# A new order of the tasks in a two-sequence attention and feed-forward kernel

## The edit

Another order of the same tasks.

Only the text ORDER changes, nearly everywhere in it: 1107 tasks before and 1107 after, in another order, with other banks, and some on another engine. In the causal block VectorE copies four causal outputs before and one after (causal_copy_o_v), and one and two rows of maxima (causal_copy_max_v). In the two local layers the tasks on VectorE change so: rope_add_v from 6 to 10, scale_v from 7 to 9, weigh_v from 11 to 13, copy_q_v from 3 to 6, copy_k_v from 1 to 2, copy_o_v from 7 to 9, copy_p_v from 17 to 16; their twins on GpSimd and ScalarE change by the same number the other way. Of the 159 lines on either side these are the start, the lines with some of the moved tasks, and the end:

```diff
 ORDER = """
-causal_variance:0:0:0 causal_x_turn:0:0:0:s0 causal_center:0:0:0:s1 causal_copy_x:0:0:0 causal_copy_w:0:0:0
-causal_project:0:0:0:s2 causal_x_turn:0:0:1:s3 masks:0:0:0 causal_variance:0:0:1 causal_seed:0:0:1 causal_rstd:0:0:1
-causal_copy_x:0:0:1 causal_seed:0:0:0 causal_rstd:0:0:0 causal_project:1:0:0:s0 causal_add_bias:0:0:0 causal_add_bias:1:0:0
-causal_rope_cos:1:0:0 causal_project:1:0:1:s1 causal_project:0:0:1:s3 causal_rope_sin:1:0:0 causal_rope_add:1:0:0
-causal_pack:1:0:0 causal_copy_v:0:0:0 causal_rope_cos:0:0:0 causal_rope_sin:0:0:0 causal_rope_add:0:0:0 causal_q_turn:0:0:0:s2
-causal_pack:0:0:0 causal_add_bias:0:0:1 causal_add_bias:1:0:1 causal_rope_cos:1:0:1 causal_k_turn:0:0:0:s0 causal_rope_cos:0:0:1
-causal_q_turn:2:0:0:s3 causal_rope_sin:1:0:1 causal_copy_q:0:0:0 causal_copy_k:0:0:0 causal_q_turn:1:0:0:s2 causal_rope_sin:0:0:1
-causal_rope_add:0:0:1 causal_rope_add:1:0:1 causal_scores:6:0:0:pa causal_copy_q:2:0:0 causal_scores:7:0:0:pb split_high:0:0:0
...
-causal_copy_o_v:0:0:0 causal_select:12:0:0 causal_select:16:0:0 causal_values:4:0:0:s0 causal_scores_t:17:0:0:s3
...
-limit:0:0:0 rope:3:0:0 causal_select:37:0:1 rope_add_v:4:0:0 seed:0:0:0 causal_values:13:0:1 causal_values:15:0:1 newton:0:0:0
...
-project_qk:3:1:1:pa copy_k:1:1:0 turn_q:3:1:0:s1 square:3:1:1 copy_q:3:1:0 turn_k:3:1:0:s3 rope_add:2:1:1 rope_add:3:1:1
...
-square_sums:3:1:1 rope:3:1:1 limit:0:1:1 seed:0:1:1 scores:1:1:0:pb project_v:0:1:1:s2 rope_add:4:1:1 copy_v:0:1:1 shift_v:0:1:1
-shift_v:0:1:0 scores:0:1:0:pa row_max:1:1:0 exp:2:1:0 newton:0:1:1 scale_v:2:1:1 scale_v:3:1:1 row_max:0:1:0 rope_add:5:1:1
-rope_add:6:1:1 scale:4:1:1 scale:1:1:1 rope_add:7:1:1 turn_q:1:1:1:s3 turn_q:2:1:1:s0 turn_k:1:1:1:s1 exp:3:1:0 copy_q:1:1:1
...
-carry:0:1:1 last_variance:1:0:0 product:0:1:1 last_seed:1:0:0 down:0:1:1:pa gelu:1:1:1 gelu:2:1:1 last_rstd:0:0:0 hidden:2:1:1:s2
-product:1:1:1 last_rstd:1:0:0 down:1:1:1 product:2:1:1 last_down:0:1:1 last_variance:0:0:1 last_down:1:1:1 last_seed:0:0:1
-last_variance:1:0:1 last_seed:1:0:1 last_finish:0:0:0 last_rstd:0:0:1 last_rstd:1:0:1 last_finish:0:0:1 last_finish:1:0:0
-last_store:0:0:1 last_store:1:0:0 last_finish:1:0:1 last_store:0:0:0 last_store:1:0:1
+causal_x_turn:0:0:0:s0 causal_variance:0:0:0 masks:0:0:0 causal_center:0:0:0:s1 causal_seed:0:0:0 causal_copy_w:0:0:0
+causal_copy_x:0:0:0 causal_project:0:0:0:s2 causal_variance:0:0:1 causal_x_turn:0:0:1:s3 causal_seed:0:0:1 causal_rstd:0:0:1
+causal_project:1:0:0:s1 causal_copy_x:0:0:1 causal_rstd:0:0:0 causal_add_bias:0:0:0 causal_project:1:0:1:s0 causal_add_bias:1:0:0
+causal_rope_sin:0:0:0 causal_rope_cos:0:0:0 causal_copy_v:0:0:0 causal_rope_add:0:0:0 causal_rope_cos:1:0:0 causal_add_bias:1:0:1
+causal_pack:0:0:0 causal_rope_sin:1:0:0 causal_k_turn:0:0:0:s3 causal_rope_add:1:0:0 causal_pack:1:0:0 causal_project:0:0:1:s2
+causal_copy_k:0:0:0 causal_q_turn:0:0:0:s1 causal_add_bias:0:0:1 causal_rope_sin:1:0:1 causal_q_turn:3:0:0:s0
+causal_rope_cos:0:0:1 causal_copy_q:0:0:0 causal_rope_cos:1:0:1 causal_scores:7:0:0:pa causal_q_turn:1:0:0:s2
+causal_rope_add:1:0:1 causal_q_turn:2:0:0:s3 causal_row_max:7:0:0 causal_copy_q:1:0:0 split_high:0:0:0 causal_pack:1:0:1
...
+causal_values:5:0:0 split_low:0:0:0 causal_exp:23:0:0 causal_exp:20:0:0 causal_values:7:0:0 causal_copy_o:0:0:0
...
+causal_values:14:0:1 newton:0:0:0 causal_select:37:0:1 causal_values:13:0:1 rope_add_v:6:0:0 scale:4:0:0 causal_o_turn:1:0:1:s0
...
+copy_v:0:1:1 rope_add_v:4:1:1 seed:0:1:1 turn_k:1:1:0:s0 rope_add_v:3:1:1 copy_k:3:1:0 project_v:1:1:1:s1 newton:0:1:1
+copy_k:1:1:0 copy_v:1:1:1 scores:1:1:0:pa scale_v:0:1:1 scale:2:1:1 rope:3:1:1 turn_q:0:1:1:s3 scale:1:1:1 turn_q:1:1:1:s0
+scale:4:1:1 copy_q:1:1:1 row_max:1:1:0 scores:0:1:0:pb copy_q:0:1:1 scale:5:1:1 copy_v:2:1:1 scale_v:3:1:1 exp:2:1:0 shift_v:0:1:1
...
+copy_q_v:2:1:1 exp:0:1:0 invert:1:1:0 scores:3:1:0:pa rope_add_v:6:1:1 weigh:2:1:0 copy_k_v:2:1:1 copy_k:1:1:1 copy_k_v:0:1:1
...
+down:0:1:1:pb gelu:1:1:1 gelu:2:1:1 product:1:1:1 hidden:2:1:1:s2 last_rstd:1:0:0 down:1:1:1 product:2:1:1 last_down:0:1:1
+last_variance:0:0:1 last_down:1:1:1 last_variance:1:0:1 last_seed:0:0:1 last_rstd:0:0:1 last_seed:1:0:1 last_finish:0:0:0
+last_rstd:1:0:1 last_store:0:0:0 last_finish:0:0:1 last_finish:1:0:0 last_store:0:0:1 last_finish:1:0:1 last_store:1:0:0
+last_store:1:0:1
 """
```

More of the change, by code:

```diff
@@ L93 @@
[L93 to L102, removed]
@@ L187 @@
-weigh:2:0:0 weigh:3:0:0 p_turn:3:0:0:s3 square:3:0:1 rope:2:0:1 shift_v:0:0:0 values:0:0:0:s1 rope_add:3:0:1 rope_add:2:0:1
-square_sums:3:0:1 p_turn:2:0:0:s2 copy_o:0:0:0 scores:2:0:0:pb copy_p:3:0:0 copy_p:2:0:0 limit:0:0:1 values:1:0:0:s1 seed:0:0:1
-newton:0:0:1 copy_v:3:0:1 row_max:2:0:0 out:0:0:0:s3 rope:3:0:1 rope_add:4:0:1 scale_v:2:0:1 copy_o:1:0:0 rope_add:5:0:1 exp:4:0:0
-scale:5:0:1 exp:5:0:0 rope_add_v:7:0:1 scale:1:0:1 scale:4:0:1 turn_k:2:0:1:s2 out:1:0:0 turn_k:0:0:1:s0 turn_q:2:0:1:s1
@@ L191 @@
-copy_q:2:0:1 copy_k:0:0:1 scores:3:0:0:pa copy_k:2:0:1 rope_add_v:6:0:1 invert:2:0:0 scale_v:6:0:1 turn_q:1:0:1:s1 copy_q:1:0:1
-scale:3:0:1 scale:0:0:1 turn_q:0:0:1:s0 row_max:3:0:0 weigh_v:5:0:0 scale:7:0:1 weigh:4:0:0 copy_q:0:0:1 turn_k:3:0:1:s2
-copy_k:3:0:1 turn_k:1:0:1:s1 copy_k:1:0:1 turn_q:3:0:1:s0 p_turn:4:0:0:s2 ground:0:0:1 p_turn:5:0:0:s1 copy_p_v:4:0:0
-copy_p_v:5:0:0 copy_q:3:0:1 shift_v:0:0:1 exp:6:0:0 scores:0:0:1:pb values:2:0:0:s0 row_max:0:0:1 exp:7:0:0 exp:0:0:1 invert:3:0:0
@@ L221 @@
-turn_k:0:1:1:s2 exp:0:1:0 scale:7:1:1 scale:0:1:1 invert:1:1:0 weigh_v:2:1:0 scores:3:1:0:pb p_turn:2:1:0:s3 copy_q_v:2:1:1
-weigh_v:3:1:0 copy_k:1:1:1 copy_p_v:2:1:0 turn_k:3:1:1:s0 exp:1:1:0 p_turn:3:1:0:s1 turn_q:0:1:1:s3 scale:6:1:1 row_max:3:1:0
-copy_k_v:0:1:1 copy_p:3:1:0 invert:0:1:0 scores:2:1:0:pa copy_k:3:1:1 scale:5:1:1 turn_k:2:1:1:s1 exp:6:1:0 turn_q:3:1:1:s0
-copy_k:2:1:1 exp:7:1:0 weigh:0:1:0 p_turn:0:1:0:s2 values:1:1:0:s1 copy_q_v:0:1:1 row_max:2:1:0 weigh:1:1:0 p_turn:1:1:0:s3
@@ L230 @@
-out:2:1:0 p_turn:1:1:1:s1 copy_o:3:1:0 out:3:1:0 p_turn:2:1:1:s0 p_turn:3:1:1:s3 copy_p_v:1:1:1 exp:5:1:1 residual:0:1:0
-invert:2:1:1 weigh:4:1:1 copy_p:2:1:1 scores:3:1:1:pa values:0:1:1:s1 copy_o:0:1:1 row_max:3:1:1 copy_p_v:3:1:1 stat_turn:0:1:0:s0
-weigh:5:1:1 p_turn:5:1:1:s2 p_turn:4:1:1:s1 exp:6:1:1 copy_p_v:5:1:1 out:0:1:1:s3 copy_p:4:1:1 variance:0:1:0 exp:7:1:1
-invert:3:1:1 values:1:1:1:s2 weigh:6:1:1 copy_o:1:1:1 weigh_v:7:1:1 values:2:1:1:s1 copy_o_v:2:1:1 out:1:1:1 rstd_seed:0:1:0
@@ L234 @@
-rstd:0:1:0 p_turn:7:1:1:s0 p_turn:6:1:1:s2 copy_p_v:7:1:1 copy_p_v:6:1:1 rstd_turn:0:1:0:s1 normalise:0:1:0 out:2:1:1 carry:0:1:0
-values:3:1:1:s0 copy_o_v:3:1:1 gate:2:1:0:s2 out:3:1:1 gate:0:1:0:s1 gate:1:1:0:s0 residual:0:1:1 gelu:0:1:0 gelu:2:1:0 gelu:1:1:0
-stat_turn:0:1:1:s3 variance:0:1:1 rstd_seed:0:1:1 hidden:0:1:0:s1 product:0:1:0 hidden:1:1:0:s2 hidden:2:1:0:s0 rstd:0:1:1
-product:1:1:0 product:2:1:0 down:0:1:0:pb rstd_turn:0:1:1:s3 normalise:0:1:1 down:1:1:0 gate:0:1:1:s1 last_down:0:1:0
@@ new lines @@
+causal_row_max:8:0:0 causal_scores:3:0:0:pb causal_q_turn:1:0:1:s2 causal_rope_sin:0:0:1 causal_scores:9:0:0:pa
+causal_row_max:3:0:0 causal_q_turn:3:0:1:s0 causal_row_max:9:0:0 causal_scores:2:0:0:pb causal_q_turn:0:0:1:s3
+causal_rope_add:0:0:1 causal_row_max:2:0:0 causal_scores:1:0:0:pa causal_copy_q:0:0:1 causal_copy_q:3:0:1 causal_pack:0:0:1
+causal_copy_q:2:0:1 causal_scores:0:0:0:pb causal_copy_q:1:0:1 causal_row_max:1:0:0 causal_k_turn:0:0:1:s3 causal_row_max:0:0:0
+causal_scores:14:0:0:pa causal_copy_k:0:0:1 causal_max_turn:0:0:0:s0 causal_row_max:14:0:0 causal_scores:12:0:0:pb
@@ new lines @@
+causal_scores_t:0:0:0:s2 causal_exp:9:0:0 causal_scores:15:0:0:pb causal_exp:4:0:0 causal_scores:13:0:0:pa causal_select:9:0:0
+causal_row_max:15:0:0 causal_exp:0:0:0 ffn_shift:0:1:0:s1 causal_select:0:0:0 causal_row_max:13:0:0 causal_select:1:0:0
+causal_select:4:0:0 causal_scores_t:8:0:0:s3 causal_scores:4:0:0:pb ffn_gain:0:1:0 causal_select:3:0:0 causal_exp:8:0:0
+causal_select:5:0:0 causal_exp:7:0:0 causal_max_turn:1:0:0:s2 causal_row_max:4:0:0 causal_select:8:0:0 causal_values:0:0:0:s3
+causal_copy_max:1:0:0 causal_select:7:0:0 tables:0:1:0 causal_scores_t:10:0:0:s1 causal_scores:5:0:0:pa causal_exp:10:0:0
@@ new lines @@
+causal_scores_t:24:0:0:s3 causal_select:26:0:0 causal_scores:13:0:1:pb causal_exp:24:0:0 causal_select:23:0:0
+causal_max_turn:3:0:0:s1 causal_exp:29:0:0 causal_select:22:0:0 causal_row_max:13:0:1 causal_scores_t:25:0:0:s3 causal_exp:28:0:0
+causal_values:8:0:0:s0 causal_select:29:0:0 causal_exp:25:0:0 causal_select:28:0:0 causal_copy_max_v:3:0:0 causal_scores:6:0:1:pa
+causal_select:24:0:0 causal_scores:2:0:1:pb causal_row_max:6:0:1 causal_scores_t:31:0:0:s2 causal_row_max:2:0:1
+causal_scores_t:32:0:0:s3 causal_scores:1:0:1:pa causal_exp:32:0:0 causal_exp:31:0:0 causal_o_turn:1:0:0:s1 causal_select:31:0:0
@@ new lines @@
+causal_row_max:1:0:1 causal_select:25:0:0 causal_scores_t:30:0:0:s3 causal_scores_t:27:0:0:s2 causal_exp:30:0:0
```

(84 more changed lines are left out.)

153 lines of the change are left out of this document (42 added, 111 removed).

## What the kernel has to compute

```python
x = x + _layernorm(_L0_attn_ref(_layernorm(x), Wq, bq, Wk, bk, Wv, bv, Wo, bo))   # x: (16, 512, 128)
x = x + _layernorm(_L0_ffn_ref(_layernorm(x), wqkv, q_scale, ..., b2))

def _L0_attn_ref(...):
    q, k = _rope(q), _rope(k)
    scores = jnp.where(causal, jnp.einsum('bhtd,bhsd->bhts', q, k) / scale, -jnp.inf)
    return (softmax(scores) @ v) @ Wo + bo

def _layer(x, ...):                       # twice (DEPTH = 2)
    q, k, v = split(shift_token(x) @ wqkv)
    q, k = l2norm(q) * qs, l2norm(k) * ksc
    q, k = rotary_xpos(q, k)
    x = x + local_attention(q, k, v) @ wo
    h = normalised(shift_token(x)) * lg + lb
    a, g = split(h @ w1 + b1)
    return x + (a * gelu(g)) @ w2 + b2
```

## Where the time went without the edit

| what | value |
|---|---|
| time, median of 3 runs | 319.76 us (319.56 to 320.44) |
| time of the profiled execution | 319.85 us |
| its span, slowest core | 318.1 us (cores: 316.3 to 318.1) |
| busy share of the span | TensorE 87%, VectorE 84%, ScalarE 61%, GpSimd 44% |
| chain that ended last | TensorE 41%, VectorE 38%, issue 8%, ScalarE 6%, GpSimd 1% |

### One profiled run, no edit

How to read it: one execution, slowest core, us unless ns; L and a number is a source line. 1 busy time by engine, 2 the same in 40 slices (tenths; PEclk the granted TensorE clock), 3 DMA queues, 4 the chain that set the end, 5 groups by cost and what they waited for, 6 DMA issues and landing times.

```text
span 318.1 us, 6700 instructions; the slowest of 8 cores (316.3 to 318.1 us)
## 1 busy us (share of the span) xinstructions
...
## 2 busy tenths in 40 slices
...
DMA packets 4832, 9.88 MB, mean 31 GB/s; under 512 B 704, under 2 KB 3520, under 8 KB 4544
## 3 DMA queue, kind: packets, MB, share of 16 engines
...
## 4 chain that ended last, share of the span: by engine, by line
PE 41%; DVE 38%; issue 8%; ACT 6%; POOL 1%; DVEq 0%; ACTq 0%; POOLq 0%
DVE causal_own L924 6%; PE psum L1217 4%; PE psum L1367 4%; DVE local_own L1006 4%; PE psum L1345 4%; PE psum L1376 4%; PE psum L1355 4%; PE psum L1252 3%; DVE ss L988 3%; PE psum L1239 3%; PE psum L1169 3%; PE psum L1394 3%; DVE crossed_qk L1008 2%; PE psum L1342 2%; DVE crossed_qk L1007 2%
## 5 line engine op out<-in xcount | busy, mean ns | idle before, releaser
L728 ACT ACTIVATE causal_own<-psum 128x512 f32<-128x512 f32 x80 | 43.7, 609 | 24.2 <-PE psum L1239 24.0
L924 DVE TENSOR_REDUCE causal_own<-psum 128x2 f32<-128x768 f32 (+3 forms) x44 | 48.3, 1123 | 7.2 <-PE psum L1220 7.0
L534 POOL TENSOR_TENSOR local_own<-local_own,crossed_qk 128x512 f32<-128x512 f32 x26 | 33.8, 1318 | 37.4 <-DVE crossed_qk L1008 37.4
L795 ACT ACTIVATE local_own<-psum,neg_max 128x128 f32<-128x128 f32 x128 | 45.3, 388 | 4.0 <-DVE neg_max L1020 3.5
L616 POOL TENSOR_TENSOR idle<-idle 128x1 f32<-128x1 f32 x80 | 18.0, 225 | 56.8 <-ACT causal_own L728 56.7
L550 POOL TENSOR_TENSOR local_own<-local_own,rden 128x512 f32<-128x512 f32 x21 | 24.2, 1165 | 35.6 <-DVE rden L1073 35.6
L1217 PE MATMUL psum<-causal_kT,causal_qT 128*128 128x512 f32 (+3 forms) x128 | 30.4, 346 | 2.6 <-DVE causal_own L924 1.5
L1239 PE MATMUL psum<-causal_qmT,causal_kT 128*128 128x384 f32 (+3 forms) x128 | 30.7, 346 | 0.6 <-ACT causal_own L728 0.6
L545 POOL TENSOR_TENSOR local_own<-local_own,rs 128x512 f32<-128x512 f32 x25 | 29.3, 1194 | 3.7 <-DVE rs L349 3.0
L640 POOL TENSOR_SCALAR_AFFINE_SELECT causal_own<-causal_own 128x256 f32<-128x256 f32 (+1 forms) x80 | 29.5, 369 | 0.0
L795 ACT ACTIVATION_READ_ACCUMULATOR local_own<-psum,neg_max 128x1 f32 x128 | 29.1, 227 | 0.0
...
## 6 DMA issues: line engine op xcount, KB each, us to landing
...
```

The lines of the kernel that those rows point to most:

```text
L534: eng.tensor_tensor(qk[b][:, i, which], qk[b][:, i, which], crossed_of(i, l, b)[:, which], ALU.add).then_inc(roped[on_vector("rope_add", n ...
L728: act.activation(probs_c[b][:, f % SLOTS], bank, ACT.Exp, scale=SCALE1).then_inc(read, 1)
L795: last = act.activation(probs[b][:, h % 4, i, :], bank[:, a, i * P:(i + 1) * P], ACT.Exp, bias=neg_max[b][:, h, i:i + 1], accum_out=sums[b ...
L924: dve.tensor_reduce(qpack[b][:, i, js[0]:js[-1] + 1, two, NEG_MAX].rearrange("p j g -> p g j"), bank[:, :, 0:len(js) * w].rearrange("p g ( ...
```

## Measured

New time over old: 1.0072, so slower.

The new order took 322.93 us in the median (319.76 before); the ratio to before is 1.0072, with a 95% interval from 1.0046 to 1.0098, so that it is slower by about 2.3 us. Ratios, and spans given over several executions, leave out those in which the cores of one die ran slower at a lower granted clock, as in one of the five after (340.78 us), while medians of times hold all executions. In the profiled execution the slowest core's span was 320.6 us (before 318.1), the fastest 317.5 (316.3).

A forecast was written before the change was run, and what follows sets the result against it. The prediction took TensorE to bound most of the run, VectorE the start and both rotary stages. From 319.8 us it took 1.0 for the keys packed first and 0.8 for the second layer: 318.0 us, range 314.5 to 321.5.

The forecast's parts named there:

- The bias addition 0.8 us sooner at the start: At the start: with the first sequence's seed taken first, the bias addition should start some 0.8 us sooner.
- Keys packed before queries: At the start: masked key copy hides under query packing, first score 2.1 us sooner; half counted, 1.0 us.
- 0.8 us net won in the second layer: Second layer, second sequence: GpSimd work moved to VectorE shortens rotary to scores about 2 us, VectorE pays back some 1.2.
- The strongest way to the other side: Stages where VectorE is full: about 7 us of added work, a third paid, about 322 us; chance of slower 0.25.

## Looking back

### Why the prediction was wrong

- **The bias addition 0.8 us sooner at the start, as the first sequence's seed is taken first.** Mis-sized. The first sequence's seed, the start value of the Newton steps of its layernorm, was indeed taken early, at 5.70 us, but its Newton steps stayed behind the second sequence's on VectorE, so the addition still waited for the second sequence's input. From that landing to the addition the cores took 3.6 to 4.1 us before and 3.4 after (3.7 in one): 0.2 us sooner in most.

- **Keys packed before queries, so the first scores come sooner; half of it, 1.0 us, is kept.** Right in size, in part by luck: 2.1 us were expected at the first scores, and that half of them is kept was a guess. Counted from the bias addition, the key copy ended 2.9 us sooner and the first maxima began 1.5 us sooner; 1.1 us was left when layer 0's attention ended. With the new order only up to the first sequence's last gated product of layer 0 and the old order behind it the kernel took 318.54 us, ratio 0.9955 (0.9937 to 0.9972), with that lead whole at the end.

- **0.8 us net won in the second layer by moving rotary work from GpSimd to VectorE.** This is the step that failed. The prediction priced only the engine changes in the second layer, took its new order to be free, and had no term for a copy by DMA or for TensorE's clock. That order cost 2.7 to 3.0 us: with the old order up to the first sequence's last gated product of layer 0 and only the new one behind it the kernel took 323.22 us, ratio 1.0113 (1.0084 to 1.0143). The gain from the moves did not come through either. With four of these operations put back on GpSimd the kernel took 322.17 us, and the median core 0.2 us more from the first bias addition to the end of its span (a length that leaves out when the input lands). They did shorten the way to the first product with the values, by some 1.3 us (estimated from its start and from TensorE's wait for the late copy just ahead of it, 0.2 to 0.4 us with the four put back and 1.2 to 1.6 us without), but the product waited for that copy all the same.

- **The strongest way to the other side: VectorE pays for the added work, 322 us.** Near the measured time, but by luck, with the wrong mechanism: the four operations put back did not give the time back, and the new order up to the second layer, with the work that it moves to VectorE there, was a gain.

**The main cause** is the new order of the second layer, and the largest part of its cost is a copy that is issued too late. The copy by DMA that shifts the first sequence's values by a window stands behind the second sequence's on the one queue that issues both, so it waits for the second sequence's last values, though its own are ready 11 us earlier. It did so before the change too, and landed 0.3 us ahead of the first product with the values. In the new order the second sequence's last values come some 2.5 us later, counted from the first bias addition, and TensorE sat idle 1.2 to 1.6 us until the copy landed; the chain of work runs through it. With that one copy issued as soon as its values were there, the new order took 321.39 us instead of 322.93, the product began without a wait, and from the first bias addition to the end the median core took 306.5 instead of 308.0 us: 1.6 of the 3.0 us that separate it from the old second layer behind the same start (305.0). The ratios to the kernel before, 1.0052 and 1.0072, have intervals that overlap, but the median core's span over several executions of each, 317.2 and 318.6 us, bears the trace out.

The DMA page of the Trainium skill, "DMA: Bandwidth & Descriptors", section "Rules for kernel authors", advises to issue a DMA early and to wait on it late; this trace agrees, with 1.6 us for it here.

The next 0.8 us go with TensorE's clock. With the early copy the one core whose granted clock stayed at full between 200 and 250 us took 305.7 us, cores with one fall to half 306.1 to 306.5, cores with two 307.2 to 307.8. With the old second layer, behind either start, no core showed a fall in that stretch. With the new order TensorE idled 1.86 us for gated products at the end of layer 0; six of the eight cores then show one fall to half, and in four of these it began within 1.4 us of the end of that wait. Over the rotary stage (195 to 240 us after the bias addition) TensorE's waits of over half a microsecond summed to 7.7 to 8.9 us in the eight cores, and to 5.5 to 5.8 us in the kernel before. That the waits bring the falls is likely, not isolated: the two cores without a fall had 8.0 and 8.9 us of them, and the kernel meant to take the 1.86 us away, by making the products earlier, turned them into one wait of 4.22 us, in whose course the clock fell in all eight cores.

The page "TensorE: Matmul & The Clock Gate" of the Trainium skill, Part 1, says that the throttled state is the default and that activity releases it; the rows agree as far as they go, with the lower level after a wait, and no fall with the old second layer, whose waits are shorter in sum.

The last 0.6 us (305.7 against 305.0) stay open. With two of VectorE's steps, the second half of layer 0's result and the last rotary step, put back to about their old places, in the new order with the early copy and the early gated products, the kernel took 326.04 us; this does not say where the 0.6 us went. The device time rose by more (2.3 us) than the median core's 1.8, since the slowest core counts: on average it lay 1.9 us above the median core with the new order and, in two series of executions, 1.2 and 1.6 us before. Cores differ in when their input lands and in how often the clock fell, but the share of either was not measured.
